# A third bank for the row maxima, single-bank steps for rotations, replication and projections, and norm and routing 23 slots later

### Which function is being tuned?

```python
xn = _layernorm(x)
# plain attention, 16 heads of 8
h = layernorm(xn, ln_gamma, ln_beta); q, k, v = split(h @ w_qkv + b_qkv)
x_plain = xn + softmax(q @ k.T / sqrt(8)) @ v @ w_out + b_out
# attention with relative positions, 16 heads of 8
s = _layernorm(xn, ln1_g, ln1_b); q, k, v = s @ wq, s @ wk, s @ wv
p = (pe @ wp)                                  # pe: sine and cosine of every distance
ac = einsum('bihd,bjhd->bhij', q, k)
bd = einsum('bihd,phd->bhip', q, p)[i, i - j]  # score of the distance i - j
src = xn + softmax((ac + bd) / sqrt(8)) @ v @ wo
x2 = _layernorm(src, ln2_g, ln2_b)             # the norm and
sel = sigmoid(x2 @ sel_w)                      # the routing that the change moves
scores, idx = top_k(sel, 4)
moe = sum over the 4 chosen experts of relu(x2 @ keys[e]) @ values[e] * score
x = x + x_plain + (src + moe)
```

### What does the change do?

Three things are done at once. The bank that was the first half of `pair` becomes a third bank of the ring for "max" steps. "rot", "rep" and "proj" are left with one bank (`half`), so each is cut into two steps, one per half, with slots of their own; the rotations' slots are spread over 11.4 slots (`ROT`, halves 1.4 to 1.6 apart) and moved about a slot ahead at their start. In all rounds but the last, norm and routing start 23 slots later (`e` in place of `r`), which puts them beside the first two groups of the next round; inside, x2T and sel stand up to a slot later, and rank, rows and scatter one or two earlier.

```diff
@@ -43,6 +43,7 @@
 NPROB = 12
 LAST_REL, LAST_PLAIN = (5,) * (ROUNDS - 1) + (4,), 7
 PV = (10, 10, 18, 18)
+ROT = (-26.2, -24.8, -23, -21.6, -19.8, -18.2, -16.4, -14.8)
 
 
 
@@ -81,40 +82,44 @@
         for n in range(2):
             put(b - 39 + n, "sum", it, n)
         put(b - 42, "zT", it)
-        put(b - 40, "proj", it, 0)
-        put(b - 34, "proj", it, 1)
+        for n, slot in enumerate((40, 38.5, 34, 32.5)):
+            put(b - slot, "proj", it, n)
         put(b - 24, "v", it, 0)
         put(b + 10, "v", it, 1)
         r = b + 16 * LAST_REL[it]
         put(r + 25, "onT", it, 0)
         put(r + 27, "out", it, 0)
+        last = it == rounds - 1
+
+        e = r if last else b + 16 * GROUPS - 25
         for n in range(3):
-            put(r + 28 + n, "ln2_stats", it, n)
+            put(e + 28 + n, "ln2_stats", it, n)
         for n in range(2):
-            put(r + 32 + n, "ln2_scale", it, n)
-        put(r + 36, "x2T", it)
-        put(r + 38, "sel", it)
+            put(e + 32 + n, "ln2_scale", it, n)
+        put(e + (36 if last else 37), "x2T", it)
+        put(e + (38 if last else 38.5), "sel", it)
         for n, slot in enumerate((40, 42, 43, 45, 46, 47, 48)):
-            put(r + slot, "top4", it, n)
-        last = it == rounds - 1
+            put(e + slot, "top4", it, n)
         for n in range(TT * TOPK):
-            put(r + 44 + (n / 2 if last else n), "gated", it, n)
-        put(r + (48.5 if last else 51), "rank", it)
+            put(e + 44 + (n / 2 if last else n), "gated", it, n)
+        put(e + (48.5 if last else 50), "rank", it)
         for n in range(3):
-            put(r + (49, 50, 50.5)[n] if last else r + 53 + n, "rows", it, n)
+            put(e + (49, 50, 50.5)[n] if last else e + 51 + n, "rows", it, n)
         for n in range(TT * TOPK):
-            put(r + 51 + n if last else r + 62 + 4 * n, "scatter", it, n)
+            put(e + 51 + n if last else e + 60 + 4 * n, "scatter", it, n)
         if last:
             for n, slot in enumerate((49.5, 51, 52.5)):
                 put(r + slot, "table", it, n)
         put(b + 16 * LAST_PLAIN + 25, "onT", it, 1)
         put(b + 16 * LAST_PLAIN + 27, "out", it, 1)
     for g in range(GROUPS * rounds):
-        put(16 * g - 27, "rep", g)
+        put(16 * g - 29.4, "rep", g, 0)
+        put(16 * g - 28, "rep", g, 1)
         put(16 * g - 27, "mask", g)
         for h in range(HG):
             if KIND[g] == 0:
-                put(16 * g - 25 + 4 * h, "rot", g, h)
+                for n in (2 * h, 2 * h + 1):
+                    put(16 * g + ROT[n], "rot", g, n)
                 put(16 * g - 23 + 4 * h, "rot_split", g, h)
         for m in range(16):
             put(16 * g - 20 + m, "max", g, m)
@@ -307,10 +312,11 @@
         def bank(name, shape):
             return ctx.enter_context(nc.psum_tensor(name, shape, F32))
 
-        ring1 = bank("ring1", [P, 2, T])
+        ring13 = bank("ring13", [P, 4, T])
+        ring1, pair = ring13[:, 0:2, :], ring13[:, 2:4, :]
+        half = ring13[:, 3, :]
         ring2 = bank("ring2", [P, 2, T])
         acc = bank("acc", [P, T])
-        pair = bank("pair", [P, 2, T])
         misc = bank("misc", [P, T])
 
...
-                elif what == "rot":
-                    k = rel_count(g) * HG + n
+                elif what == "rot" and n % 2:
+                    k = rel_count(g) * HG + n // 2
                     pool.wait_ge(pair_free, PAIR[step] + 1)
                     pool.tensor_tensor(rot_a[:, k % 2, :], rot_a[:, k % 2, :], rot_b[:, k % 2, :],
                                        ALU.add).then_inc(usum_ready, 1)
...
                 elif what == "rep":
                     act.wait_ge(pair_full, PAIR[step] + 1)
                     if g:
                         act.wait_ge(mask_ready, g)
-                    act.activation(qrep[0:96, g % 3, :], pair[0:96, 0, :], ACT.Copy)
-                    act.activation(krep[0:96, :], pair[0:96, 1, :], ACT.Copy).then_inc(pair_free, 1)
+                    if n == 0:
+                        act.activation(qrep[0:96, g % 3, :], half[0:96, :], ACT.Copy).then_inc(pair_free, 1)
+                    else:
+                        act.activation(krep[0:96, :], half[0:96, :], ACT.Copy).then_inc(pair_free, 1)
...
-                    normed = hT0 if n else hT1
+                    a, of_k = n // 2, n % 2
+                    normed = hT0 if a else hT1
                     pe.wait_ge(misc_free, MISC["zT", g, 0] + 1)
                     pair_turn(step)
-                    pe.matmul(pair[:, 0, :], w_att[:, 1 - n, 0:P], normed[:, :], start=True, stop=True)
-                    pe.matmul(pair[:, 1, :], w_att[:, 1 - n, P:2 * P], normed[:, :], start=True, stop=True)\
+                    pe.matmul(half, w_att[:, 1 - a, of_k * P:(of_k + 1) * P], normed[:, :], start=True, stop=True)\
                         .then_inc(pair_full, 1)
...
                 elif what == "rot":
 
                     pair_turn(step)
-                    pe.wait_ge(pair_free, PAIR["rep", g, 0] + 1)
+                    pe.wait_ge(pair_free, PAIR["rep", g, 1] + 1)
                     if g == 0:
                         pe.wait_ge(wpu_ready, 1)
-                    head = HEADS_OF[g] * HG + n
-                    q = qrep[0:96, g % 3, :]
-                    pe.matmul(pair[:, 0, :], wpu[0:96, head, 0:P], q, start=True, stop=True)
-                    pe.matmul(pair[:, 1, :], wpu[0:96, head, 64:192], q, start=True, stop=True).then_inc(pair_full, 1)
+                    head, at_half = HEADS_OF[g] * HG + n // 2, 64 * (n % 2)
+                    pe.matmul(half, wpu[0:96, head, at_half:at_half + P], qrep[0:96, g % 3, :], start=True, stop=True)\
+                        .then_inc(pair_full, 1)
@@ -1039,12 +1049,12 @@
                         pe.wait_ge(mask_ready, g + 1)
                     if rel(g) and t == 0:
                         pe.wait_ge(uhi_ready, rel_count(g) * HG + h + 1)
-                    if r >= 2:
-                        pe.wait_ge(ring1_free, r - 1)
-                    ins = pe.matmul(ring1[:, r % 2, :], qrep[0:96, g % 3, t * P:(t + 1) * P],
+                    if r >= 3:
+                        pe.wait_ge(ring1_free, r - 2)
+                    ins = pe.matmul(ring13[:, r % 3, :], qrep[0:96, g % 3, t * P:(t + 1) * P],
                                     kmask[0:96, HG * (g % 3) + h, :], start=True, stop=not rel(g))
                     if rel(g):
-                        ins = pe.matmul(ring1[:, r % 2, :], u_hi[:, u_of(g), h, t * P:(t + 1) * P],
+                        ins = pe.matmul(ring13[:, r % 3, :], u_hi[:, u_of(g), h, t * P:(t + 1) * P],
                                         pos_hi[:, :], start=False, stop=True)
                     ins.then_inc(ring1_full, 1)
...
                 elif what == "rot":
-                    k = rel_count(g) * HG + n
+                    k = rel_count(g) * HG + n // 2
                     dve.wait_ge(pair_full, PAIR[step] + 1)
-                    if k >= 2:
-                        dve.wait_ge(ulo_ready, k - 1)
-                    dve.tensor_tensor(rot_a[:, k % 2, :], pair[:, 0, :], cos_t[:, :], ALU.mult)
-                    dve.tensor_tensor(rot_b[:, k % 2, :], pair[:, 1, :], sin_t[:, :], ALU.mult)\
-                        .then_inc(pair_free, 1)
+                    if n % 2 == 0:
+                        if k >= 2:
+                            dve.wait_ge(ulo_ready, k - 1)
+                        dve.tensor_tensor(rot_a[:, k % 2, :], half, cos_t[:, :], ALU.mult).then_inc(pair_free, 1)
+                    else:
+                        dve.tensor_tensor(rot_b[:, k % 2, :], half, sin_t[:, :], ALU.mult).then_inc(pair_free, 1)
                 elif what == "max":
-                    dve.tensor_reduce(negmax[:, g % 2, t, h:h + 1], ring1[:, r % 2, :], AX.X, ALU.max,
+                    dve.tensor_reduce(negmax[:, g % 2, t, h:h + 1], ring13[:, r % 3, :], AX.X, ALU.max,
                                       negate=True).then_inc(ring1_free, 1)
```

More of the change, by code:

```diff
@@ L647, in _ @@
                 elif what == "mask":
-                    pool.wait_ge(pair_free, PAIR["rep", g, 0] + 1)
+                    pool.wait_ge(pair_free, PAIR["rep", g, 1] + 1)
                     settle()
@@ L769, in _ @@
                     act.wait_ge(pair_full, PAIR[step] + 1)
-                    act.activation(q_hi[:, n, :], pair[:, 0, :], ACT.Identity, bias=col(C_BQ if n else C_Z))
-                    act.activation(k_hi[:, n, :], pair[:, 1, :], ACT.Identity, bias=col(C_BK if n else C_Z))\
-                        .then_inc(hi_ready, 1)
+                    a = n // 2
+                    if n % 2 == 0:
+                        act.activation(q_hi[:, a, :], half, ACT.Identity, bias=col(C_BQ if a else C_Z)).then_inc(hi_ready, 1)
+                    else:
+                        act.activation(k_hi[:, a, :], half, ACT.Identity, bias=col(C_BK if a else C_Z)).then_inc(hi_ready, 1)
                 elif what == "rep":
@@ L1016, in _ @@
```

(24 more changed lines are left out.)

### What did one profiled run look like?

One profiled execution on the slowest core, in us unless ns is written; L12 is line 12 of the kernel. 1 busy time (PEld: TensorE's weight loads), 2 busy tenths in 40 slices (PEclk: granted clock), 3 DMA queues, 4 the chain that ended last, 5 costly groups with the idle time before them and its releaser, 6 DMA issues.

```text
span 2145.3 us, 29241 instructions
## 1 busy us (share of the span) xinstructions
PE 1895.4 (88%) x9518; PEld 1250.3 (58%) x9518; DVE 1345.4 (63%) x2824; ACT 1126.8 (53%) x1956; POOL 945.4 (44%) x1119
## 2 busy tenths in 40 slices
PE   5999899989999998999899989998998596677786
PEld 3665576556556665665566557655664395444444
DVE  5556856685667567656765685668556144788743
ACT  1455555555545555555555555555546253788831
POOL 3332435254515443344435343525441344777525
PEclk8999999999999999999999999999999698787888
DMA  1000000000000000000000000000003575111141
GB/s 49 1 1 6 1 6 13 8 1 8 13 6 4 10 8 6 3 11 9 5 5 12 11 1 6 13 3 1 8 11 86 167 216 154 52 56 57 50 116 53
DMA packets 85295, 66.70 MB, mean 31 GB/s; under 512 B 11710, under 2 KB 77007, under 8 KB 85146
## 3 DMA queue, kind: packets, MB, share of 16 engines
q1 hardware_dynamic: 66874, 38.13, 6.4%
q0 software_dynamic: 11072, 23.16, 3.4%
q10 hardware_dynamic: 7200, 3.54, 0.6%
HBM read 36.20 MB, written 29.12 MB: 30 GB/s over the span
## 4 chain that ended last, share of the span: by engine, by line
PE 63%; DVE 15%; POOL 10%; issue 6%; SPq 2%; ACT 2%; DMA 1%; POOLq 0%; DVEq 0%; ACTq 0%
PE ring L1044 10%; PE acc L1084 10%; PE ring L1067 8%; POOL yg L709 6%; PE ring L1071 5%; PE ring L1072 5%; PE ring L1073 5%; DVE negmax L1512 5%; PE ring L1047 3%; DVE rot_a L1503 2%; DVE rot_b L1504 2%; PE misc L982 2%; PE misc L989 1%; SPq L535 1%; POOL xs L718 1%
## 5 line engine op out<-in xcount | busy, mean ns | idle before, releaser
L1512 DVE TENSOR_REDUCE negmax<-ring 128x1 f32<-128x512 f32 x1024 | 693.9, 687 | 445.6 <-PE ring L1044 248.3
L785 ACT ACTIVATE probs<-ring 128x512 f32<-128x512 f32 x1024 | 604.0, 597 | 607.3 <-PE ring L1073 408.7
L1044 PE MATMUL ring<-kmask,qrep 96*128 96x512 f32 x1024 | 457.6, 447 | 72.5 <-DVE negmax L1512 70.5
L1067 PE MATMUL ring<-qrep,kmask 128*128 128x512 f32 x1024 | 416.1, 407 | 10.5 <-ACT probs L785 8.8
L1044 PEld LDWEIGHTS ring<-kmask,qrep 96*128 96x128 f32 x1024 | 195.0, 190 | 281.7 <-DVE negmax L1512 154.8
L612 POOL TENSOR_TENSOR pool_spare<-neghalf 128x1 f32<-128x1 f32 x64 | 12.4, 194 | 583.8 <-ACT krep L778 581.5
L658 POOL TENSOR_TENSOR rot_a<-rot_a,rot_b 128x512 f32<-128x512 f32 x128 | 163.7, 1279 | 214.0 <-DVE rot_b L1504 213.5
L1084 PE MATMUL acc<-probs,vext 128*9 128x512 f32 x2048 | 249.4, 605 | 0.0
L1067 PEld LDWEIGHTS ring<-qrep,kmask 128*128 128x128 f32 x1024 | 195.1, 191 | 66.3 <-ACT qrep L794 14.8
L663 POOL TENSOR_TENSOR u_lo<-rot_a,u_hi 128x512 fp32r<-128x512 f32 x128 | 165.7, 1295 | 99.0 <-ACT u_hi L790 99.0
L1047 PE MATMUL ring<-pos_hi,u_hi 128*128 128x512 f32 x512 | 206.5, 403 | 0.0
(11 more groups left out here) (309 smaller groups left out, 2759.8 us busy)
## 6 DMA issues: line engine op xcount, KB each, us to landing
ys<-y_tm SPq DMA_DIRECT2D x40, 256.0 KB, 2.7
zin<-xs SPq DMA_DIRECT2D x120, 64.0 KB, 2.1
zin<-xs SPq DMA_DIRECT2D x48, 65.0 KB, 1.8
zin<-xs ACTq DMA_DIRECT2D x40, 64.0 KB, 2.3
xs<-zeros SPq DMA_DIRECT2D x33, 64.0 KB
zin<-xs SPq DMA_DIRECT2D x16, 130.0 KB, 2.1
x_in<-in_x SPq DMA_DIRECT2D x8, 256.0 KB, 2.7
xs<-xk,slots POOLq DMA_INDIRECT x128, 2.3
```

What stands on the lines that cost most here:

```text
L785: act.activation(probs[:, i % NPROB, :], ring2[:, i % 2, :], ACT.Exp, scale=float(HD) ** -0.5).then_inc(ring2_free, 1)
L1044: ins = pe.matmul(ring1[:, r % 2, :], qrep[0:96, g % 3, t * P:(t + 1) * P], kmask[0:96, HG * (g % 3) + h, :], start=True, stop=not rel(g))
L1067: ins = pe.matmul(ring2[:, r % 2, :], kmask[:, HG * (g % 3) + h, at_keys], qrep[:, g % 3, :], start=True, stop=not rel(g))
L1512: dve.tensor_reduce(negmax[:, g % 2, t, h:h + 1], ring1[:, r % 2, :], AX.X, ALU.max, negate=True).then_inc(ring1_free, 1)
```

### How fast was the old version?

| what | value |
|---|---|
| time, median of 3 (lowest to highest) | 2145.91 us (2145.09 to 2156.08) |
| the profiled execution, its own time | 2147.14 us |
| its span in the trace | 2145.3 us |
| mean granted TensorE clock | 0.952 |
| TensorE matmul busy | 1895.4 us, 88% of the span |
| VectorE busy | 1345.4 us, 63% |
| ScalarE busy | 1126.8 us, 53% |
| GpSimd busy | 945.4 us, 44% |
| chain that ended last, by engine | TensorE 63%, VectorE 15%, GpSimd 10% |
| one row maximum on VectorE (L1512) | 687 ns, 1,024 of them, 693.9 us |

### What did the forecast say?

The prediction took TensorE to bound the attention, its idle time being the most recoverable. Terms: 28 + 21 - 4 = 45 us, so 2145.9 - 45 = about 2100 us, range 2060 to 2132 us.

### What happened to the run time?

Run time went down by 2.5%.

The changed kernel takes 2095.49 us (median of four, 2093.7 to 2098.47). The kernel before, run beside it, takes 2149.58 us, so the ratio is 0.9748 (95% interval 0.972 to 0.9776): 54 us less.

A forecast was written before the change was run, and what follows sets the result against it.

The forecast's parts named there:

- TensorE sets the pace: Attention: over 200 us of the middle TensorE is busy 188.90 us, VectorE only 129.47 us.
- The ceiling: Attention: the change can recover at most TensorE's idle time, 11.1 us per 200 us, some 90 us over eight rounds.
- Norm and routing moved out of the burst: Round's end: moved 23 slots, beside prob steps of four matmuls, this work frees about 4 us in seven rounds, 28 us.
- the burst: Round's end: VectorE's norm and routing beside next round's rotations and two-matmul maxima; its stretch has 5.9 us idle TensorE.
- The rotations' halves: Rotations: halves with a third bank hold maxima half of 1.3 us; saves 2.6 us times eight, 21 us.
- The third bank: Maxima's ring of two banks runs dry; a third, priced together with the rotations' halves, saves 21 us.
- The start, one bank after the other: Kernel start: first projections and replications, one bank after the other with nothing covering them, cost some 4 us.
- The other side: One bank: 26 more handovers per round; half costing 0.60 us each lose 62 us, about 2160 us; slower has chance 0.09.

### Why the range held, and which step missed

The main cause of the measured 54 us is that VectorE holds TensorE up less. Over the execution, TensorE's waits for a bank of the row maxima fell from 70.5 to 3.4 us. With 31.8 us of new waits at the rotations, its idle time in the attention fell by 31.4 us, and its busy time there by 27.0 us, as hold-ups lengthen that too; a round of 203.9 us became one of 195.4 us. The forecast of 2100 us came this near to the measured 2095 us in part by luck: the move of norm and routing gave 18 us where 28 us were forecast, and the rest of the change gave 33 us where 21 less 4 us were forecast, mostly from earlier starts that the sum did not have.

The parts, each added on the chip to the kernel of the line above. The gain is the difference of the medians, the first line's to the 2147.17 us of the kernel before beside it; so the gains sum to 52 us, while the 54 us are against 2149.58 us. The differences of 4 and 5 us are not clear of the noise.

| step | time, ratio to before | gain | TensorE's wait for a maximum | TensorE idle and busy in the attention |
|---|---|---|---|---|
| kernel before | 2147.17 us | | 70.5 us | 89.2 and 1504.5 us |
| norm and routing 23 slots later | 2128.75 us, 0.9914 | 18 us | 53.0 us | 81.1 and 1492.4 us |
| rotations and replications started earlier | 2108.78 us, 0.9811 | 20 us | 31.1 us | 61.7 and 1493.5 us |
| second product of a rotation set apart | 2103.73 us, 0.9793 | 5 us | 31.2 us | 58.6 and 1493.7 us |
| all on one bank, half by half, the freed bank unused | 2107.93 us, 0.9809 | -4 us | 17.8 us | 56.3 and 1492.8 us |
| the freed bank as third bank of the maxima | 2095.49 us, 0.9748 | 12 us | 3.4 us | 57.8 and 1477.5 us |

- *TensorE sets the pace, and its idle time of 11.1 us in 200 us, some 90 us in all, is the most to be had.* The pace: yes, TensorE's share of the chain that ended last rose from 63 to 70%. The ceiling was not one: TensorE's busy time fell too, by 26.4 us over the execution with the same number of matmuls. A matmul behind a wait overlaps with none before it and takes 0.50 in place of 0.40 us, hold-ups shorter than the overlap of two matmuls (0.17 us) leave no idle time, and some 4 us (an estimate) is the granted clock.
- *Norm and routing moved out of the burst: 28 us, 4 us in each of seven rounds.* The mechanism was right, the size was not. Alone it gave 18 us, by the profiled runs 3.2 us a round; the group of four heads beside which the burst began went from 25.3 to 21.9 us. The 4 us were read from the stretch from 200 to 250 us with 5.9 us of idle time, and not all of that was the burst's: in the kernel after, with the burst gone from there, the stretch still has 4.3 us. On top of the other changes the move gave 26 us (2121.34 to 2095.49 us), by estimate two thirds of it through the clock: with the burst left in place, TensorE's waits at the rotations, up to 4.1 us long, had the granted clock at its lower level of 1.2 GHz for 54.1 us of the attention, against 13.0 us.
- *The rotations' halves, each holding the maxima half as long, with a third bank: 21 us.* This is the step that missed, in its cause. With the two products of a rotation set apart and nothing else, the kernel gained 5 us, within the noise, when the rotations started early, and lost 44 us when they did not, where ScalarE was then held at every rounding (229.9 us of waits). The Trainium skill, in "PSUM — Partial Sum Buffer", section "Engine vs sequencer instructions", says that the queues of ScalarE, VectorE and GpSimd are strict FIFO; the trace agrees, as the exponentials behind the held roundings came late to TensorE, which waited 30.6 us for them after 11.9 us. What brought 20 us was that the rotations *start* earlier, the four of a group by 1.2, 2, 2.8 and 3.4 slots (the replications ahead of them by 2.4), which the prediction did not weigh at all. It is not mainly the longer lead on the rounding: with only the rounding moved 1.9 slots later, ScalarE's wait fell as far (100.8 to 33.6 us) and only 4 us came of it.
- *What the earlier start does.* The traces show a rotation whose 1.3 us on VectorE were followed by maxima before, so that TensorE waited 0.57 us for a bank, and one after the earlier start that a pv step follows (products with the values, 1.83 us until TensorE's next matmul), under which VectorE catches up. With pv steps moved behind the old rotations the wait for a maximum fell from 53.0 to 34.7 us and seven of the eight groups of a round became 3.6 us shorter together, as much as the earlier starts gave them. The time stayed at 2130.43 us all the same: the step that copies out the attention's results had moved along and held a bank that the routing's rank matmul needs. TensorE waited there 14.2 us in all, and right behind these waits its granted clock fell to 1.2 GHz (37.5 us at that level in the attention, 13.7 us before; by estimate 12 us lost). So this cause is shown in the waits and in seven groups of eight; that it is all that the earlier starts do is not shown.
- *The third bank* was priced together with the halves. Alone it is 12 us (ratio 0.9809 without it, 0.9748 with it), and not as idle time: waits moved from the maxima (17.8 to 3.4 us) to the rotations (12.2 to 24.0 us), and TensorE's busy time fell, from 1885.7 to 1869.0 us. The 21 us for the halves and the bank were exceeded only because the unforeseen earlier starts filled the place of the halves.
- *The start, one bank after the other: 4 us.* It was 5.6 us in the profiled executions: the first transpose of the maxima went from 61.0 to 66.6 us.
- *The other side: 26 more handovers per round through one bank make TensorE wait.* The mechanism exists, and the wide slots hold it off. With both halves at the old common slots the kernel took 2330.81 us, and 233.2 us of waits stood at rotations, replications and projections. With the wide slots 31.8 us of waits at the rotations remain, so that the 67.1 us of waits taken from the maxima left TensorE only 31.4 us less idle in the attention; the rest of the gain is busy time.

The bank had to come from somewhere. The Trainium skill gives 8 PSUM banks per partition, in "PSUM — Partial Sum Buffer", section "Specifications (TRN2)"; the kernel's own allocation agrees, 2 + 2 + 1 + 2 + 1 banks before.

### What carries over to other kernels?

Where all engines walk through one list of steps in order, ask of every side job on the reading engine what the feeding engine does just behind it: placed ahead of work that does not need the reader, or beside the feeder's own heavy steps, it cost little here; placed ahead of work that needs the reader at once, it cost waits. Before giving a buffer from a side job to the main ring, look for slots far enough apart for the side job's halves: here the same banks took 2095 us with 1.4 to 1.6 slots between halves and 2331 us with none, at the old starts. And a step that is set later must not come close to a step of another engine that waits for its result, or the wait only moves. Look at the granted clock behind each long wait of TensorE as well: the kernel with only norm and routing moved and the one with the pv steps (the products with the values) moved too had TensorE idle for 81 and 77 us in the attention, and the clock took an estimated 12 us more from the second.

### What did the runs show that was not expected?

- Taking away 67 us of one engine's waits for its reader, and adding 32 us elsewhere, also took 26.4 us off its busy time.
- Of ScalarE's 100.8 us of waiting for a sum, two thirds went with the rounding moved later, and 4 us of time came of it, while another 129 us of the same wait (229.9 us) came with a loss of 44 us. What differs is TensorE: in the dear case it waited itself, 30.6 us for exponentials after 11.9 us, and the granted clock stood at 1.2 GHz for 67.1 us of the attention, against 13.7 us with the move of norm and routing alone. By estimate that is 27 of the 44 us.
- Moving one step by 1.5 slots (the pv steps) took 18 us from one wait and gave it back at a matmul of another part of the kernel, the rank: seven waits of up to 2.3 us, each with a stretch at the lower clock behind it.
- A comparison of the routing on VectorE took 1.38 us where GpSimd's sum of a rotation ran when it started, and 0.68 us where none ran.
